# Expert weights fetched in one piece or in two halves, in a mixture-of-experts stage

## The diff under test

The layout of w_split for the first and third weights is put in order of q: first the high and the low part of the columns of q = 0, then those of q = 1 with the biases. The buffer of each parity becomes two buffers with a semaphore each. The first half is transferred once the products of q = 0 of the tile two earlier are done, the second under the old condition. TensorE waits for each half before the products of its q; ScalarE also waits for the second half, where the biases lie. The registers with the expert and with whether it changes are loaded once for both halves. In the first pass the stores to w_split are cut into more pieces.

```diff
+    PART = W13 // parts
-        w13_all = [sb(f"w13_{p}", [P, 2 * W13 + 2 * parts], F32R) for p in range(2)]
+        w13_all = [[sb(f"w13_{q}{p}", [P, 2 * PART + (2 * parts if q == parts - 1 else 0)], F32R) for q in range(parts)]
+                   for p in range(2)]
...
-        def load_w(eng, n, to, at, done, *waits):
+        def load_w(eng, n, *loads):
 
             e = eng.value_load(tile_of["expert"][0:1, bass.ds(n, 1)], min_val=0, max_val=E - 1)
             changed = eng.value_load(tile_of["new"][0:1, bass.ds(n, 1)], min_val=0, max_val=1)
-            for sem, count in waits:
-                wait(eng, sem, count)
-            eng.dma_start(words(to[:, :]), weights[:, bass.ds(e * W_ALL + at, to.shape[1])], cond=changed).then_inc(done, 16)
+            for to, at, done, waits in loads:
+                for sem, count in waits:
+                    wait(eng, sem, count)
+                eng.dma_start(words(to[:, :]), weights[:, bass.ds(e * W_ALL + at, to.shape[1])], cond=changed)\
+                    .then_inc(done, 16)
...
-                    load_w(sp, n, w13_all[par % 2], 0, w13_loaded[par % 2], (h13_done, (n - 1) * parts),
-                           (h_ready, (n - 1) * parts))
+                    p = par % 2
+                    load_w(sp, n, (w13_all[p][0], 0, w13_loaded[p][0], ((h13_done, (n - 2) * parts + 1),)),
+                           (w13_all[p][1], 2 * PART, w13_loaded[p][1], ((h13_done, (n - 1) * parts), (h_ready, (n - 1) * parts))))
...
                 if q == 0:
                     pe.wait_ge(zlo_ready, s + 1)
-                    pe.wait_ge(w13_loaded[p % 2], landed(s, p % 2))
+                pe.wait_ge(w13_loaded[p % 2][q], landed(s, p % 2))
                 wait(pe, h_ready, (s - 1) * parts + q + 1)
...
-                            last = pe.matmul(h_ps[q][:, which, :], w13(p, part)[:, which, c, q * P:(q + 1) * P],
+                            last = pe.matmul(h_ps[q][:, which, :], w13(p, q, part)[:, which, c, :],
...
                 act.wait_ge(h13_done, s * parts + q + 1)
+                if q == 0:
+                    act.wait_ge(w13_loaded[p % 2][parts - 1], landed(s, p % 2))
...
-                            sp.dma_start(w_split[:, bass.ds(at, HALF_W)], words).then_inc(w_stored, 32)
+                            at = i * (W_ALL // 2) + low * PART
+                            sp.dma_start(w_split[:, bass.ds(at, PART)], words[:, 0:PART]).then_inc(w_stored, 16)
+                            sp.dma_start(w_split[:, bass.ds(at + 2 * PART, HALF_W - PART)], words[:, PART:])\
+                                .then_inc(w_stored, 16)
```

More of the change, by code:

```diff
@@ L203, in first_pass @@
     W13, W2 = 4 * HALF_W // 3, 2 * HALF_W // 3
+    PART = W13 // 2
+    assert W13 - HALF_W < PART < HALF_W
     assert SEQS == 2 * E and W_ALL % 2 == 0
@@ L468, in body @@
                         if half == 0:
-                            at = i * (W_ALL // 2) + low * W13
-                            sp.dma_start(w_split[:, bass.ds(at, HALF_W)], words).then_inc(w_stored, 32)
+                            at = i * (W_ALL // 2) + low * PART
+                            sp.dma_start(w_split[:, bass.ds(at, PART)], words[:, 0:PART]).then_inc(w_stored, 16)
+                            sp.dma_start(w_split[:, bass.ds(at + 2 * PART, HALF_W - PART)], words[:, PART:])\
+                                .then_inc(w_stored, 16)
                         else:
                             at = (i - 1) * (W_ALL // 2)
-                            sp.dma_start(w_split[:, bass.ds(at + low * W13 + HALF_W, W13 - HALF_W)],
+                            sp.dma_start(w_split[:, bass.ds(at + (1 + low) * PART + HALF_W, W13 - HALF_W)],
                                          words[:, 0:W13 - HALF_W]).then_inc(w_stored, 16)
@@ L1235, in expert_tiles @@
         own_ready = sem("own_ready")
-        w13_loaded = [sem(f"w13_loaded{p}") for p in range(2)]
+        w13_loaded = [[sem(f"w13_loaded{q}{p}") for q in range(parts)] for p in range(2)]
         w2_loaded = [sem(f"w2_loaded{p}") for p in range(2)]
@@ L1259, in words, with w13 @@
             return ap.bitcast(F32)
-        def w13(p, part):
-            return w13_all[p % 2][:, part * W13:(part + 1) * W13].rearrange("p (a b n) -> p a b n", a=2, b=CC)
+        def w13(p, q, part):
+            return w13_all[p % 2][q][:, part * PART:(part + 1) * PART].rearrange("p (a b n) -> p a b n", a=2, b=CC)
         def w2(p, part):
@@ L1267, in bias @@
         def bias(p, which, q):
-            at = 2 * W13 + which * parts + q
-            return words(w13_all[p % 2][:, at:at + 1])
-        def load_w(eng, n, to, at, done, *waits):
+            at = 2 * PART + which * parts + q
+            return words(w13_all[p % 2][parts - 1][:, at:at + 1])
+        def load_w(eng, n, *loads):
             e = eng.value_load(tile_of["expert"][0:1, bass.ds(n, 1)], min_val=0, max_val=E - 1)
             changed = eng.value_load(tile_of["new"][0:1, bass.ds(n, 1)], min_val=0, max_val=1)
-            for sem, count in waits:
-                wait(eng, sem, count)
-            eng.dma_start(words(to[:, :]), weights[:, bass.ds(e * W_ALL + at, to.shape[1])], cond=changed).then_inc(done, 16)
+            for to, at, done, waits in loads:
[3 more added lines that the diff above has]
+                    .then_inc(done, 16)
         @block.sync
@@ L1386, in body @@
                 if inside(i, tiles):
-                    load_w(act, i, w2_all[par % 2], 2 * W13 + 2 * parts, w2_loaded[par % 2], (y_done, i - 1))
+                    load_w(act, i, (w2_all[par % 2], 2 * W13 + 2 * parts, w2_loaded[par % 2], ((y_done, i - 1),)))
                 for q in range(parts):
@@ L1749, with by_parts @@
     w1, w3, w2 = get("ffn_w1"), get("ffn_w3"), get("ffn_w2")
-    ffn = [chunked(w[e]).reshape(128, -1) for e in range(w1.shape[0]) for w in (w1, w3, w2)]
+    def by_parts(a, b):
+        both = _np.stack([chunked(a), chunked(b)], 1)
+        return both.reshape(128, 2, both.shape[2], -1, 128).transpose(0, 3, 1, 2, 4).reshape(128, -1)
+    ffn = [w for e in range(w1.shape[0]) for w in (by_parts(w1[e], w3[e]), chunked(w2[e]).reshape(128, -1))]
     ffn += [chunked(get(n)).reshape(128, -1) for n in ("ffn_ws1", "ffn_ws3", "ffn_ws2")]
```

## The computation

```python
logits = (xt @ gate_w.T + gate_b).astype(jnp.float32)
scores = jax.nn.softmax(logits, axis=-1)
top_w, top_i = jax.lax.top_k(scores, TOPK)                 # 2 of 8
gate_dense = jnp.sum(jax.nn.one_hot(top_i, E) * weights[..., None], axis=1)
def expert(w1e, b1e, w3e, b3e, w2e, b2e):                  # w: 256 x 256
    h = jax.nn.silu(xt @ w1e.T + b1e) * (xt @ w3e.T + b3e)
    return h @ w2e.T + b2e
y = jnp.einsum('etd,te->td', outs, gate_dense)
z = jax.nn.silu(xt @ ws1.T + bs1) * (xt @ ws3.T + bs3) @ ws2.T + bs2
return (y + z).reshape(Bq, Sq, D)
```

## Baseline

| | us |
|---|---|
| median of 3 runs | 1198.72 |
| lowest, highest | 1197.28, 1200.83 |
| profiled execution, its own time | 1196.12 |
| profiled execution, span | 1194.3 |
| TensorE busy in the span | 1002.6 (84%) |
| VectorE busy | 881.1 (74%) |
| GpSimd busy | 771.5 (65%) |
| ScalarE busy | 568.3 (48%) |

### One profiled run, no edit

One profiled execution on the slowest core, in us unless ns is written; L12 is line 12 of the kernel. 1 busy time (PEld: TensorE's weight loads), 2 busy tenths in 40 slices (PEclk: granted clock), 3 DMA queues, 4 the chain that ended last, 5 costly groups with the idle time before them and its releaser, 6 DMA issues. The chain is left out here.

```text
span 1194.3 us, 22910 instructions
## 1 busy us (share of the span) xinstructions
PE 1002.6 (84%) x6344; PEld 888.9 (74%) x6344; DVE 881.1 (74%) x2211; ACT 568.3 (48%) x1013; POOL 771.5 (65%) x790
## 2 busy tenths in 40 slices
PE   0668899999999999999997784979999999999452
PEld 0456678787877888788876674969998999989331
DVE  3588888988898889888986324746776767766496
ACT  3344575557545754565454422524443434434265
POOL 2233876787678767877777442446766766666598
PEclk9878999999999999999998876989999999999655
DMA  4232432343234333443331128578668787787797
GB/s 134 75 111 93 146 120 84 126 163 119 90 126 154 119 102 130 139 129 100 125 120 67 54 78 286 116 196 195 112 115 200 141 181 178 165 195 167 190 367 323
DMA packets 105204, 174.05 MB, mean 146 GB/s; under 512 B 13229, under 2 KB 75336, under 8 KB 102856
## 3 DMA queue, kind: packets, MB, share of 16 engines
q1 hardware_dynamic: 73960, 121.09, 30.9%
q0 software_dynamic: 26592, 35.67, 16.5%
q10 hardware_dynamic: 4608, 16.78, 3.9%
HBM read 173.53 MB, written 78.21 MB: 211 GB/s over the span
## 5 line engine op out<-in xcount | busy, mean ns | idle before, releaser
L1500 POOL DMA_INDIRECT sum_y<-e_y,e_row_at x142 | 223.6, 1575 | 43.6 <-issue 39.4
L1334 PE MATMUL e_h_ps<-e_z_hi,e_w 128*128 128x256 f32 x1136 | 219.0, 287 | 23.7 <-DMA e_w<-w_split 12.4
L1334 PEld LDWEIGHTS e_h_ps<-e_z_hi,e_w 128*128 128x128 f32 x1136 | 184.0, 194 | 26.4 <-issue 17.3
L1157 POOL DMA_INDIRECT slots_x<-f_xf,f_at x128 | 144.0, 1125 | 37.7 <-issue 37.6
L1334 PE MATMUL e_h_ps<-e_z_lo,e_w 128*128 128x256 f32 x568 | 161.9, 285 | 0.0
L1376 ACT ACTIVATE e_act_h<-e_h_ps,e_w 128x256 f32<-128x256 f32 x142 | 67.5, 475 | 196.4 <-PE e_h_ps L1334 165.8
L1350 PE MATMUL e_y_ps<-e_w,e_h_hi 128*128 128x256 f32 x568 | 118.4, 292 | 1.2 <-DVE e_h_lo L1422 1.1
L1415 DVE SCALAR_TENSOR_TENSOR e_h<-e_h_ps,e_w,e_act_h 128x256 f32<-128x256 f32 x142 | 68.2, 483 | 68.4 <-ACT e_act_h L1376 53.3
L621 PE MATMUL f_h_ps<-f_f_hi,f_w_hi 128*128 128x512 f32 x256 | 107.4, 420 | 6.7 <-ACT f_act_h L762 3.9
L1334 PEld LDWEIGHTS e_h_ps<-e_z_lo,e_w 128*128 128x128 f32 x568 | 109.9, 193 | 0.0
L882 DVE RECIPROCAL f_den<-f_den 128x256 f32<-128x256 f32 (+1 forms) x48 | 109.2, 2278 | 0.6
(11 more groups left out here) (222 smaller groups left out, 2990.9 us busy)
## 6 DMA issues: line engine op xcount, KB each, us to landing
e_w<-w_split SPq DMA_DIRECT2D x71, 1026.0 KB
e_w<-w_split ACTq DMA_DIRECT2D x71, 512.0 KB
e_x_in<-slots_x SPq DMA_DIRECT2D x71, 260.0 KB
f_x_in<-x SPq DMA_DIRECT2D x16, 512.0 KB
f_x_res<-x SPq DMA_DIRECT2D x16, 512.0 KB, 5.7
x_dram<-f_x SPq DMA_DIRECT2D x16, 512.0 KB, 2.9
sum_y<-f_y SPq DMA_DIRECT2D x32, 256.0 KB, 2.2
c_acc<-sum_y SPq DMA_DIRECT2D x16, 512.0 KB, 7.4
```

The source lines that it names most:

```text
L1157: pool.indirect_dma_start(out=slots_x[:, :], out_offset=bass.IndirectOffsetOnAxis(ap=at[p][:, j, k:k + 1], axis=0), in_=xf[p][:, j, :], in ...
L1334: last = pe.matmul(h_ps[q][:, which, :], w13(p, part)[:, which, c, q * P:(q + 1) * P], z[p % 2][:, c, :], start=(n == 0), stop=(n == 5))
L1500: pool.indirect_dma_start(out=dst[:, :], out_offset=bass.IndirectOffsetOnAxis(ap=row_at[p][:, j:j + 1], axis=0), in_=y[p][:, j, :], in_off ...
```

## Measured

The kernel now needs 1.3% less time.

| | before | after |
|---|---|---|
| median, us | 1199.78 (4 runs, the three above and one beside the changed kernel) | 1184.59 (4 runs) |
| lowest, highest | 1197.28, 1201.13 | 1182.50, 1189.16 |
| profiled execution, span | 1196.12, 1194.3 | 1182.50, 1180.7 |

The ratio is 0.9871 with a 95% interval of 0.9839 to 0.9903. The kernel is 15.2 us faster by the medians, 13.6 us by the spans of the two profiles. In the two later series the kernel before had medians of 1197.19 (19 runs) and 1197.26 (13 runs); against those the gain is some 12.6 us. The single executions of one kernel lie up to 4 or 5 us from its median (1193.0 to 1202.0 in the 19 runs), so a reading from a single profile is that uncertain too.

A forecast was written before the change was run, and what follows sets the result against it. The prediction took TensorE as the limit of the expert stage, idle only at changes of expert. A gross gain of 11 to 12 us less 3 to 4 us coming back left about 8 us net: 1190.5 us, range 1186 to 1196.5.

The forecast's parts named there:

- a gross gain of 11 to 12 us: TensorE's weight waits at changes of expert, 14.6 us in ten waits, shrink by 11 to 12 us before anything comes back.
- the 4.4 us waits at the first change aren't touched: First change of expert: TensorE's 4.4 us waits for VectorE follow slow scatter-adds into sum_y and stay as they are.
- Of the weight waits there remain about 3 us: Changes of expert: of TensorE's single weight waits of 0.9 to 2.1 us, about 3 us in all remain.
- The landing of the first half: Weight transfer at a change: with two transfers on one queue the first half lands 2 to 3 us sooner.
- Part comes back, 3 to 4 us: All changes: TensorE, arriving up to 3 us earlier, waits for VectorE held up by scatter-adds, costing 3 to 4 us.
- The feared wait of TensorE for VectorE behind a change: Behind changes of expert: TensorE waits for VectorE, held by a slow scatter-add, 3 to 4 us over all changes.
- the earlier release of the first half brings little: Sync queue: it reaches the issue some 2 us after the x load, when the old condition is nearly met; little gain.
- the rest costs nothing: Extra wait per tile and extra narrower stores in the first pass lie beside TensorE's work, about 0.
- The feared slower case: Extra transfers in 71 tiles delay x loads; smaller pieces lengthen saturated stretches 1 us per change beyond gains; about 1203 us; 0.03.

## Review

### Why the prediction was wrong, and where it was right

**The main cause of the gain is that TensorE waits for the halves separately.** With the changed kernel left as it is but both halves awaited before a tile's first product, the time was 1197.8 us, that of the kernel before (1197.2, ratio 0.9994, 0.9972 to 1.0017); with the halves awaited one by one it is 1184.6 us. Two narrower transfers without the separate waits gave 1197.7 us. The direction and this mechanism were forecast; the size was not: 1190.5 us, with a lower bound of 1186.0, against 1184.6. The sum was a gross gain of 11 to 12 us on the weight waits, less 3 to 4 us given back, about 8 net, and nothing at the first change of expert, where TensorE waits 4.4 us twice for VectorE. By the two profiles the weight waits gave 8.3 us, the waits for VectorE at the first change 4.2 and TensorE's clock behind the stalls 2.6, together 15.1; the expert stage became 13.4 us shorter, so 1.7 came back. All of these are from one trace of each kernel.

**The step that failed: "the 4.4 us waits at the first change aren't touched".** They fell from 8.7 us together to 4.5, and at the first two changes the clock fell to 1.2 GHz behind one stall in place of three, which gave 2.6 us more. These 6.8 us, put at nothing, are what took the time below the range. The other two errors, told below, went partly against each other: the weight waits gave some 3 us less than forecast, and some 2 us less came back. The two stalls ended as follows.

The first (4.39 us before, 2.84 after) was not shortened by awaiting halves: the weights of its tile had landed by about 783, since the DMA engines were at a share of 0.04 from 783 to 785, and the product began at 785.48. It followed the scatter-add that VectorE waits for, which landed some 1.8 us sooner after its issue in the changed kernel. Kernels that fetch in two pieces and await both had stalls of 2.5 and 3.9 us in that place; how much of the shortening is due to the change and how much to chance stays open.

The second (4.30 us before, 1.65 after) needed two things. VectorE's wait for its scatter-add was 7.6 us before and 5.5 after; and TensorE must not wait for the whole of the weights. The kernels with two transfers that await the whole have the first without the second: VectorE waited 5.3 and 5.4 us there, yet TensorE stalled 4.30 and 3.51 us, now for the weights. In one of them the stall ended at 795.66, 8.0 us after the issue of the weights, when VectorE's products had been done since 794.5. In the changed kernel the first product of this tile began 7.0 us after the issue (785.84 to 792.83), as soon as VectorE was done. The profile names only what came last, so the wait for the weights that runs beside the one for VectorE shows in a trace only where it ends later. What makes the scatter-add land sooner isn't shown: in all five kernels with two transfers and VectorE's waits in place this wait is 4.2 to 5.5 us, but these are single traces, and with VectorE freed a scatter-add beside the first refill took longer with two transfers (7.3 us) than with one (6.1).

There is one more tie, through the sync queue. In the kernel before, at the first change:

```profile
785.25 0.33 SPq L1288 DMA_DIRECT2D e_x_in<-slots_x  x1
787.75 0.02 SPq L1277 DMA_DIRECT2D e_w<-w_split  x1
```

and in the same kernel with VectorE freed of its waits for scatter-adds:

```profile
781.70 0.33 SPq L1280 DMA_DIRECT2D e_w<-w_split  x1
```

The weight transfer stands in the queue behind the x load; the x load waits until VectorE has read an earlier tile's rows, and VectorE reads them only after its wait for a scatter-add. So a late scatter-add at the first tile of a change makes the weights of the second tile late (787.75 against 781.70). With the same scatter traffic but VectorE free the change was worth 10.2 us (1189.4 to 1179.1), in the full kernels 13 to 15. The difference of 3 to 5 us is the part that needs VectorE's waits. It is near the resolution of these runs.

**"Of the weight waits there remain about 3 us": 6.3 us remained.** They fell from 14.6 us to 6.3, so this term gave 8.3 us, not 11 to 12; it was off against the gain. The landing of the first half was not the fault. At the fourth change the one-piece transfer was issued at 950.44 and its product began at 957.65, 7.2 us later; after the change the pair for the same tile was issued from 942.38 and its product began at 947.22, 4.8 us later, without a wait. So the first half landed at least 2.4 us sooner than the whole had, and 2 to 3 had been put down. What was left out is that a stall of one tile gives time to the transfer of the next. The second tile of this change had no stall before, because the first had been held 2.10 us; after, it waited 0.73 us for its own first half. At the third change the two tiles had stalls of 1.58 and 1.39 us. The first is gone, so TensorE arrives at the second tile 1.5 us earlier (it was 6.85 us ahead of the kernel before in front of the first tile and 8.36 behind it), and the wait there should be 1.39 + 1.5 less the 1.4 us that half a tile's products last, 1.5 us; 1.22 us was measured. The prediction had subtracted 1.4 us from every wait by itself. First tiles kept 2.9 us of 10.1, second tiles 3.4 of 4.5.

**"Part comes back, 3 to 4 us": some 1.7 us did, and not as a wait.** The feared wait of TensorE for VectorE behind a change doesn't occur: the only ones in the changed kernel are the two at the first change. VectorE did wait longer for scatter-adds, 33.3 us over the stage against 28.6. Behind the third change, where the prediction feared it, a wait of 2.47 us that ended at 925.15 became one of 2.80 us that ended at 917.11, 8.0 us sooner, while TensorE was ahead by 8.2. Behind the fourth a wait of 0.99 us became 3.41, and TensorE stood for none of it. The 1.7 us are what is left between the sum above and the stage: four of the tiles behind the second change took 4.79 to 4.88 us in place of 4.68, 0.6 us together, and the rest is spread over the changes. What slows them isn't shown.

**Right: the earlier release of the first half brings little.** With the first half released under the old condition the kernel took 1184.5 us, with the earlier release 1184.6. In the kernel before the queue issues x at 907.72 and the weights at 909.65, 1.93 us later; after, with the early release, x at 905.54 and the weights from 907.56, 2.02 us later. So the condition doesn't set this time. What lies between the two in the program are two register loads; that they set it was not tested.

**Right: the rest costs nothing.** The extra wait per tile and the narrower stores of the first pass don't show: the first turn of the expert stage begins at 737.73 us before and 737.37 after. The feared slower case, longer saturated stretches through narrower pieces, didn't occur: with the cut by columns alone the time was unchanged (ratio 1.0001, 0.9980 to 1.0023).

The Trainium skill bears on the two cuts. Its page "DMA: Bandwidth & Descriptors", section "Queues, rings and completion order", says that a DMA engine takes turns between queues at the granularity of packets. By that narrower rows could have let the scatter-adds through sooner. The cut by columns gained no time here; VectorE's wait at the second tile of the first change was shorter with it, 5.4 us against 7.6, but so it was with the cut by partitions, which leaves the rows as they are, 4.9 us. The same page of the Trainium skill, section "Rules for kernel authors", advises against two transfers to disjoint halves of the partitions, because they share the same engines, and for one of 128 partitions. The measurement goes the same way and further: cut by partitions the kernel took 1214.2 us, 17 us more.

### What to carry to other kernels

When a product can start on part of an operand, cut the transfer along the order in which it is used and wait for each part where it is used; here the cut without the separate waits was worth nothing, and the cut by partitions cost 17 us. Before a stall is left out of the sum because the profile names another releaser, ask which further waits of the same instruction end within a microsecond or two of it, whether the named one delays them through a shared queue, and whether the change could shorten the named one too. Stalls of neighbouring tiles aren't independent: one that is removed takes lead time from the next, so a part of it turns up there.

### What the runs showed that was not expected

Cutting the one-megabyte transfer by partitions made the kernel 17 us slower (1214.2 against 1197.2 us), while cutting it by columns made no difference (1197.7). TensorE's weight waits were 25.9 us in 10 stalls with the first cut and 14.2 us in 9 with the second.

TensorE's granted clock fell to 1.2 GHz behind stalls much shorter than the 4.4 us ones, but not behind every one of a length. In the kernel before it fell behind one of 1.89 us (at 809.90) and stayed at 2.4 GHz behind one of 2.10 us (at 957.65). With VectorE freed of the scatter-adds it fell behind one of 2.12 us (at 907.32): from 908 to 911 it was 0.54 of full. In the changed kernel it fell behind the stall of 2.84 us alone, and stayed up behind those of 1.65 and 1.38. So shortening a stall can pay twice, and whether it does isn't told by its length alone.
